# A fused Mamba block and mixture of experts: side products at other places of the steps, and expert pairs dealt unevenly over the steps

### What does this kernel compute?

```python
def step(h, inp):                       # scan over 1024 positions, 16 states, 512 channels
    dt, bt, ct, xt = inp
    dA = jnp.exp(dt[:, :, None] * A[None])
    h = dA * h + dt[:, :, None] * bt[:, None, :] * xt[:, :, None]
    y = jnp.einsum('bds,bs->bd', h, ct) + D * xt
    return (h, y)
...
delta = jax.nn.softplus(jnp.einsum('bld,ed->ble', delta_in, dt_proj_w) + dt_proj_b)
...
return jnp.einsum('ble,de->bld', y * _silu(z), out_proj_w)
...
aff = jax.nn.sigmoid(logits)
top_v, top_i = jax.lax.top_k(aff, K)    # 8 of 32 experts for each token
...
shared = jnp.dot(silu(jnp.dot(x, Wg_s) + bg_s) * (jnp.dot(x, Wu_s) + bu_s), Wd_s) + bd_s
gate = silu(jnp.einsum('th,ehi->eti', x, Wg) + bg[:, None, :])
up = jnp.einsum('th,ehi->eti', x, Wu) + bu[:, None, :]
down = jnp.einsum('eti,eih->eth', gate * up, Wd) + bd[:, None, :]
routed = jnp.einsum('te,eth->th', w_full, down)
return (shared + routed).reshape(b, s, h)
...
xn = _layernorm(x, axis=-1)
x = x + mamba(xn, ...) + ffn(xn, ...)   # x: (4, 1024, 256)
```

### What does the change do?

`SHARE` gives each of the 16 steps of a chunk a weight, by which the pairs are dealt: 5 in step 8, 6 in steps 3, 4, 12 and 13, 9 in step 10 and 8 in the others; the dealing ends one step earlier. The first half of `out0` moves from place (2, 3) to (2, 2), behind `yT3`, and its second half from (3, 1) to (2, 3). `sh_up` joins `sh_gate` at (5, 2), with its VectorE product. `convolve(2)` joins `convolve(1)` at (8, 1). The two halves of the product `dt3` move from (13, 1) and (13, 2) to (13, 3) and (14, 1); with them `take_dt(3)` goes to (14, 1), the third exp to (13, 3), the fourth to (14, 2) ahead of the log, `softplus_back(2)` to (14, 1), and the corrections of GpSimd are called in twos, at (12, 2) and (14, 1). The order of the fixed work within a step stays. `in_proj` and `shared` are called once for each half of the contraction, both at one place, with the same matmuls. The hunks that are left out only rewrite loops and conditions.

```diff
 ALL_STEPS = CHUNKS * NS
 SPREAD_PER_STEP = 8
 FIRST_MOE = 38
+SHARE = (8, 8, 8, 6, 6, 8, 8, 8, 5, 8, 9, 8, 6, 6, 8, 8)
 GU_COLS = 4 * NI
 W_COLS = GU_COLS + DM
 W_RING = 6
 X_RING = 4
 COL_RING = 8
-LAST_MOE = 122
+LAST_MOE = 121
 U_SLOTS = 8
 
 
 def pairs_in(n):
 
-    span = LAST_MOE - FIRST_MOE
-    at = min(max(n - FIRST_MOE, 0), span)
-    upto = min(max(n + 1 - FIRST_MOE, 0), span)
-    return list(range(at * PAIRS // span, upto * PAIRS // span))
+    def before(step):
+        return sum(SHARE[m % NS] for m in range(FIRST_MOE, min(step, LAST_MOE)))
+    here = [before(step) * PAIRS // before(LAST_MOE) for step in (n, n + 1)]
+    assert here[1] - here[0] <= 2
+    return list(range(*here))
 
 
 def wait(eng, semaphore, value):
...
 
 
         SIDE = {
-            (0, 1): ("own", "Dx0"), (0, 2): ("own", "Dx1"), (0, 3): ("own", "Dx2"), (1, 1): ("own", "Dx3"),
-            (1, 2): ("post", "yT0"), (1, 3): ("post", "yT1"), (2, 1): ("post", "yT2"), (2, 2): ("post", "yT3"),
-            (3, 1): ("post", "out0"), (3, 3): ("post", "out1"),
-            (4, 1): ("own", "z0"), (4, 2): ("own", "z1"), (4, 3): ("own", "z2"), (5, 1): ("own", "z3"),
-            (5, 2): ("own", "sh_gate"), (5, 3): ("own", "sh_up"),
-            (6, 1): ("pre", "xnT0"), (6, 2): ("pre", "xnT1"), (6, 3): ("pre", "wT"),
-            (7, 1): ("pre", "x0"), (7, 2): ("pre", "x1"), (7, 3): ("pre", "x2"), (8, 1): ("pre", "x3"),
-            (10, 2): ("pre", "bc"), (10, 3): ("pre", "bcT"),
-            (11, 2): ("pre", "dt0"), (12, 1): ("pre", "dt1"), (12, 3): ("pre", "dt2"), (13, 2): ("pre", "dt3"),
-            (15, 3): ("pre", "duT0"), (15, 4): ("pre", "duT1"), (15, 5): ("pre", "duT2"), (15, 6): ("pre", "duT3"),
+            (0, 1): [("own", "Dx0")], (0, 2): [("own", "Dx1")], (0, 3): [("own", "Dx2")], (1, 1): [("own", "Dx3")],
+            (1, 2): [("post", "yT0")], (1, 3): [("post", "yT1")], (2, 1): [("post", "yT2")],
+            (2, 2): [("post", "yT3")], (2, 3): [("post", "out0")], (3, 3): [("post", "out1")],
+            (4, 1): [("own", "z0")], (4, 2): [("own", "z1")], (4, 3): [("own", "z2")], (5, 1): [("own", "z3")],
+            (5, 2): [("own", "sh_gate"), ("own", "sh_up")], (6, 1): [("pre", "xnT0")], (6, 2): [("pre", "xnT1")],
+            (6, 3): [("pre", "wT")], (7, 1): [("pre", "x0")], (7, 2): [("pre", "x1")], (7, 3): [("pre", "x2")],
+            (8, 1): [("pre", "x3")], (10, 2): [("pre", "bc")], (10, 3): [("pre", "bcT")], (11, 2): [("pre", "dt0")],
+            (12, 1): [("pre", "dt1")], (12, 3): [("pre", "dt2")], (14, 1): [("pre", "dt3")],
+            (15, 3): [("pre", "duT0")], (15, 4): [("pre", "duT1")], (15, 5): [("pre", "duT2")],
+            (15, 6): [("pre", "duT3")],
         }
         SHIFT = {"post": -1, "own": 0, "pre": 1}
...
 
             table = {
-                (3, 1): [("post", add_out(0))], (4, 2): [("post", add_out(1))],
-                (8, 1): [("pre", gate_x(0))], (8, 2): [("pre", gate_x(1))],
-                (9, 1): [("pre", gate_x(2))], (9, 2): [("pre", gate_x(3))],
-                (12, 2): [("pre", softplus_rest(0))], (13, 1): [("pre", softplus_rest(1))],
-                (13, 2): [("pre", softplus_rest(2))], (14, 1): [("pre", softplus_rest(3))],
+                (3, 1): [("post", add_out(0))], (4, 2): [("post", add_out(1))], (8, 1): [("pre", gate_x(0))],
+                (8, 2): [("pre", gate_x(1))], (9, 1): [("pre", gate_x(2))], (9, 2): [("pre", gate_x(3))],
+                (12, 2): [("pre", softplus_rest(0)), ("pre", softplus_rest(1))],
+                (14, 1): [("pre", softplus_rest(2)), ("pre", softplus_rest(3))],
             }
 
             def spread(at):
...
 
             table = {
                 (0, 1): [("own", take_Dx(0))], (0, 2): [("own", take_Dx(1))], (0, 3): [("own", take_Dx(2))],
-                (1, 1): [("own", take_Dx(3))],
-                (3, 1): [("post", take_out(0))], (3, 3): [("post", take_out(1))],
+                (1, 1): [("own", take_Dx(3))], (3, 1): [("post", take_out(0))], (3, 3): [("post", take_out(1))],
                 (4, 1): [("own", tanh_z(0))], (4, 2): [("own", tanh_z(1))], (4, 3): [("own", tanh_z(2))],
-                (5, 1): [("own", tanh_z(3))], (5, 2): [("own", shared_tanh)],
-                (6, 1): [("pre", take_xnT(0))], (6, 2): [("pre", take_xnT(1))], (6, 3): [("pre", take_wT)],
-                (7, 1): [("pre", take_x(0))], (7, 2): [("pre", take_x(1))],
-                (7, 3): [("pre", take_x(2)), ("pre", tanh_conv(0))],
+                (5, 1): [("own", tanh_z(3))], (5, 2): [("own", shared_tanh)], (6, 1): [("pre", take_xnT(0))],
+                (6, 2): [("pre", take_xnT(1))], (6, 3): [("pre", take_wT)], (7, 1): [("pre", take_x(0))],
+                (7, 2): [("pre", take_x(1))], (7, 3): [("pre", take_x(2)), ("pre", tanh_conv(0))],
                 (8, 2): [("pre", take_x(3)), ("pre", tanh_conv(1))], (8, 3): [("pre", tanh_conv(2))],
-                (9, 2): [("pre", tanh_conv(3))],
-                (10, 2): [("pre", take_bc)], (10, 3): [("pre", take_bcT)],
-                (11, 2): [("pre", take_dt(0))], (11, 3): [("pre", softplus_exp(0))],
-                (12, 1): [("pre", take_dt(1))], (12, 2): [("pre", softplus_exp(1))], (12, 3): [("pre", take_dt(2))],
-                (13, 1): [("pre", softplus_exp(2))], (13, 2): [("pre", take_dt(3))], (13, 3): [("pre", softplus_exp(3))],
-                (14, 2): [("pre", softplus_ln)],
-                (15, 3): [("pre", take_duT(0))], (15, 4): [("pre", take_duT(1))], (15, 5): [("pre", take_duT(2))],
-                (15, 6): [("pre", take_duT(3))],
+                (9, 2): [("pre", tanh_conv(3))], (10, 2): [("pre", take_bc)], (10, 3): [("pre", take_bcT)],
+                (11, 2): [("pre", take_dt(0))], (11, 3): [("pre", softplus_exp(0))], (12, 1): [("pre", take_dt(1))],
+                (12, 2): [("pre", softplus_exp(1))], (12, 3): [("pre", take_dt(2))],
+                (13, 3): [("pre", softplus_exp(2))], (14, 1): [("pre", take_dt(3))],
+                (14, 2): [("pre", softplus_exp(3)), ("pre", softplus_ln)], (15, 3): [("pre", take_duT(0))],
+                (15, 4): [("pre", take_duT(1))], (15, 5): [("pre", take_duT(2))], (15, 6): [("pre", take_duT(3))],
             }
 
             def make_uT(n, t):
...
 
             table = {
                 (1, 2): [("post", yz(0))], (1, 3): [("post", yz(1))], (2, 1): [("post", yz(2))],
-                (2, 2): [("post", yz(3))],
-                (4, 1): [("own", gate_z(0))], (4, 2): [("own", gate_z(1))], (4, 3): [("own", gate_z(2))],
-                (5, 1): [("own", gate_z(3))], (5, 2): [("own", shared_silu)], (5, 3): [("own", shared_times_up)],
-                (7, 2): [("pre", convolve(0))], (8, 1): [("pre", convolve(1))], (8, 2): [("pre", convolve(2))],
-                (9, 1): [("pre", convolve(3))],
+                (2, 2): [("post", yz(3))], (4, 1): [("own", gate_z(0))], (4, 2): [("own", gate_z(1))],
+                (4, 3): [("own", gate_z(2))], (5, 1): [("own", gate_z(3))],
+                (5, 2): [("own", shared_silu), ("own", shared_times_up)], (7, 2): [("pre", convolve(0))],
+                (8, 1): [("pre", convolve(1)), ("pre", convolve(2))], (9, 1): [("pre", convolve(3))],
                 (12, 1): [("pre", softplus_back(0))], (12, 3): [("pre", softplus_back(1))],
-                (13, 2): [("pre", softplus_back(2))], (14, 1): [("pre", softplus_back(3))],
-                (14, 3): [("pre", softplus_sum)],
+                (14, 1): [("pre", softplus_back(2)), ("pre", softplus_back(3))], (14, 3): [("pre", softplus_sum)],
                 (15, 1): [("pre", delta_x(0))], (15, 2): [("pre", delta_x(1))],
             }
 
...
-                def work(tgt):
-                    begin(name, tgt)
-                    for k in range(KM):
-                        at = (2 * i + k) * NI
-                        mm = pe.matmul(p_side[:, :], shared_w[:, at:at + NI], xnT[:, k, :],
-                                       start=(k == 0), stop=(k == KM - 1))
-                    mm.then_inc(S["filled"], 1)
+            def in_proj(name, m, k):
+                def work(tgt):
+                    if k == 0:
+                        begin(name, tgt)
+                    mm = pe.matmul(p_side[:, :], in_w[:, k, m * P:(m + 1) * P], xnT[:, k, :],
+                                   start=(k == 0), stop=(k == KM - 1))
+                    if k == KM - 1:
+                        mm.then_inc(S["filled"], 1)
+                return work
+
+            def shared(name, i, k):
+                def work(tgt):
+                    if k == 0:
+                        begin(name, tgt)
+                    at = (2 * i + k) * NI
+                    mm = pe.matmul(p_side[:, :], shared_w[:, at:at + NI], xnT[:, k, :],
+                                   start=(k == 0), stop=(k == KM - 1))
+                    if k == KM - 1:
+                        mm.then_inc(S["filled"], 1)
...
 
             table = {
```

(77 more changed lines are left out.)

### What did one profiled run look like?

The page is one execution under the profiler, slowest core; times in us unless marked ns, Lnnn a source line. Parts: engine busy times, 40 slices in busy tenths (PEclk is TensorE's granted clock), DMA queues, the critical chain, the costliest instruction groups (busy, mean ns, idle before and its releaser), DMA issues. The chain is left out here.

```text
span 2092.8 us, 30446 instructions
## 1 busy us (share of the span) xinstructions
PE 1661.5 (79%) x9804; PEld 1279.7 (61%) x9804; DVE 1332.3 (64%) x1894; ACT 1178.3 (56%) x2106; POOL 910.2 (43%) x790
## 2 busy tenths in 40 slices
PE   7774765787488888988789879798897988979886
PEld 4443443655366667766577656676676766668664
DVE  4536875778577566566665665566655566556684
ACT  1323755566466566566664666656666566655671
POOL 1123778677851353334433344333443334433330
PEclk9576977898799999999999999999999999989997
DMA  4434333343233556766666656667665766657672
GB/s 172 147 128 162 116 114 114 123 135 114 91 114 82 129 126 154 158 139 140 138 144 135 146 126 139 135 148 157 136 146 124 165 139 131 141 121 165 141 146 46
DMA packets 249547, 278.76 MB, mean 133 GB/s; under 512 B 99069, under 2 KB 201950, under 8 KB 248414
## 3 DMA queue, kind: packets, MB, share of 16 engines
q1 hardware_dynamic: 189214, 187.89, 33.1%
q0 software_dynamic: 60176, 88.94, 21.2%
HBM read 178.19 MB, written 107.05 MB: 136 GB/s over the span
## 5 line engine op out<-in xcount | busy, mean ns | idle before, releaser
L1386 PE MATMUL p_u<-ident,u_area 128*128 128x128 f32 x2048 | 343.2, 295 | 305.5 <-ACT u_area L759 276.3
L1124 DVE SCALAR_TENSOR_TENSOR y<-p_h,bcT,y 128x512 f32<-128x512 f32 x512 | 374.9, 732 | 323.5 <-PE p_h L1376 322.7
L542 POOL DMA_INDIRECT out_y<-y_rows,token_of x144 | 230.0, 1597 | 742.6 <-ACT y_rows L787 675.1
L1386 PEld LDWEIGHTS p_u<-ident,u_area 128*128 128x128 f32 x2048 | 254.0, 151 | 404.5 <-ACT u_area L759 337.4
L768 ACT ACTIVATE decay_sb<-delta,a_neg 128x512 f32<-128x512 f32 x512 | 363.5, 716 | 90.8 <-DVE h L1114 90.3
L1114 DVE TENSOR_TENSOR_SCAN h<-decay_sb,h_kept,p_u 128x512 f32<-128x512 f32 x256 | 325.8, 1273 | 70.1 <-ACT decay_sb L768 35.6
L1114 DVE TENSOR_TENSOR_SCAN h<-decay_sb,p_u 128x512 f32<-128x512 f32 x256 | 310.0, 1211 | 85.3 <-ACT decay_sb L768 75.4
L759 ACT ACTIVATE u_area<-du,bcT 128x512 f32<-128x512 f32 x512 | 361.3, 713 | 0.4
L1413 PE MATMUL p_gu<-area 128*128 128x128 f32 x2304 | 325.1, 285 | 0.0
L1376 PE MATMUL p_h<-ident,h 128*128 128x128 f32 x2048 | 305.1, 285 | 2.5 <-DVE h L1114 2.4
L1413 PEld LDWEIGHTS p_gu<-area 128*128 128x128 f32 x2304 | 285.2, 195 | 18.8 <-issue 3.1
(11 more groups left out here) (172 smaller groups left out, 1828.7 us busy)
## 6 DMA issues: line engine op xcount, KB each, us to landing
area<-in_expert_w SPq DMA_DIRECT2D x288, 384.0 KB, 4.2
row_ring<-slot_store SPq DMA_DIRECT2D x144, 256.0 KB, 4.7
x_row<-row_store SPq DMA_DIRECT2D x8, 580.0 KB, 6.6
slot_store<-spare_row SPq DMA_DIRECT2D x1, 4640.0 KB, 17.5
row_ring<-row_store SPq DMA_DIRECT2D x8, 580.0 KB, 4.9
w_col<-slot_store SPq DMA_DIRECT2D x288, 0.5 KB
odd_sum<-spare_row SPq DMA_DIRECT2D x1, 4224.0 KB, 29.1
area<-in_x SPq DMA_DIRECT2D x8, 512.0 KB, 5.1
```

What stands on the lines that cost most here:

```text
L542: pool.indirect_dma_start((io["out"], odd_sum)[j][:, :], bass.IndirectOffsetOnAxis(ap=token_of[:, k, j:j + 1].bitcast(U32), axis=0), y_row ...
L1124: dve.scalar_tensor_tensor(out=tile, in0=p_h[t % 2][:, :], scalar=bcT[c % 2][:, t, NS + s:NS + s + 1], in1=tile, op0=ALU.mult, op1=ALU.add ...
L1386: mm = pe.transpose(p_u[g % 2][:, t * P:(t + 1) * P], u_area[:, slot, g * P:(g + 1) * P], ident[:, :])
```

### How long did it take before?

| | before |
|---|---|
| median of three runs | 2098.64 us |
| profiled execution, its own time | 2094.58 us |
| its span in the trace | 2092.8 us |
| TensorE busy | 1661.5 us (79%) |
| VectorE busy | 1332.3 us (64%) |
| ScalarE busy | 1178.3 us (56%) |
| GpSimd busy | 910.2 us (43%) |
| granted TensorE clock, mean | 0.908 of full speed |

### What was expected?

TensorE's queue was taken to mostly set the pace. Removed wait -14, softplus chain +20 and dealing -20 us summed to -14 us, from 2098 to 2084 us, between 2050 and 2120.

### Faster or slower?

Run time went up by 0.69%.

The kernel after took 2115.01 us (median of 8 runs, 2113.6 to 2119.53) against 2101.77 us of the kernel before in the same session: a ratio of 1.0069, 95% interval 1.0048 to 1.0090. It is slower; 2084 us and a gain had been forecast. The profiled execution took 2115.34 us, its span is 2113.2 us.

What follows compares the result with a forecast made beforehand.

Steps and rivals of the forecast that it cites:

- Where TensorE's idle time is: Over a middle 16-step chunk: TensorE is busy 232 of 274 us, and the change can only win from its 42 us idle.
- A wait of 1.96 us in step 13 goes away: Moving the fourth dt product to step 14 removes TensorE's 1.96 us wait for u_area: 14 us less over seven chunks.
- The softplus chain costs 3 us per chunk: Step 14: both GpSimd corrections in a row and a late fourth exp add 3 us per chunk, 20 us in seven.
- these first two terms: The removed wait behind the last dt product, -14 us, and the longer softplus chain in step 14, +20 us.
- The joined shared products and the early output product cost nothing: Gate and up together, and yT3 with the first output product: TensorE waits about as long as now, no change.
- The dealing fills light steps: Pairs moved from side-heavy to light steps fill TensorE time and shorten waits: 4 us per chunk, 20 us less over five.
- VectorE's work in a light step with one pair: 1-pair steps without big side products are bound by VectorE at 8.6 us, where TensorE has about 7.5 us of work.
- The strongest way to a slower end: Step 14: held VectorE delays gating and scans by half a step, about 8 us per chunk; the kernel takes 2120 us.

### Why was the prediction wrong?

The change took 13 us more (ratio 1.0069), where 14 us less had been forecast. The main cause is the new places of the side work: with the pairs dealt evenly as before they cost 1.12 per cent (2117.77 us). Put alone into the kernel before, the softplus chain of steps 13 and 14 cost 0.59 per cent (2109.19 us), the joined convolutions and the joined shared products 0.42 (2104.9 us), the early output product 0.13 with an interval that holds zero (2100.29 us). The new dealing alone cost 0.33 per cent (2102.93 us). Both together cost less than the sum: the new places cost 1.12 with the old dealing and 0.36 on top of the new one (1.0069 against 1.0033), and the new dealing cost 0.33 at the old places and took 0.43 away at the new ones (1.0069 against 1.0112). Which of the places carries the cost in the full change is not shown: with the softplus chain put back there the ratio was 1.0075, with the early output product put back 1.0071, and the joined products were not put back.

**Where TensorE's idle time is.** The prediction took TensorE's queue for the pace, with 42 us of idle in a chunk of 274. That was right as far as it went: most of the costs that were found are waits of that queue, work that stands ahead of its transposes, and a lower clock.

**A wait of 1.96 us in step 13 goes away, 14 us less in seven chunks.** This step failed. In chunks 2 to 6 TensorE still waited 1.30 us with the side product gone, because ScalarE makes that `u_area` behind a copy of an expert pair's turned tokens, for which it waits on TensorE itself (0.93 us): 0.7 us were won, not 2. Only in chunks 0 and 1, without pairs, did the wait go away.

**The softplus chain costs 3 us per chunk, 20 us in seven.** The mechanism was right: GpSimd's two corrections stand behind one another and the fourth exp comes late, so TensorE's wait in step 14 grew from 7.64 to 10.29 us and ScalarE's wait for GpSimd's last subtract from 1.71 to 3.84. What the prediction missed is that the size hangs on the dealing. Steps 13 and 14 together, by the pairs in steps 12 and 13, in chunks 3 to 6 of the traces of nine kernels (before, after and the seven variants):

| pairs in steps 12, 13 | chain at old places, us (cases) | at new places, us (cases) |
|---|---|---|
| 1, 1 | 30.2 (2) | 30.0 (2) |
| 2, 1 | 33.7 (2) | 34.3 (2) |
| 1, 2 | 34.2 (10) | 35.7 (8) |
| 2, 2 | 38.0 (6) | 40.0 (4) |

With two pairs in step 13 the new chain costs 1.5 to 2.0 us, with one pair 0.6 at most. With one, ScalarE waits 1.88 us for GpSimd and TensorE 8.32; with two, 3.84 and 10.29. The even dealing puts two pairs into step 13 of all four chunks, the new one of only two. So the chain cost 0.59 per cent with the even dealing, while putting it back in the full change gave nothing that can be told apart (ratio 1.0075, interval 1.0052 to 1.0099, against 1.0069). The sum of these first two terms had been put at 6 us; the chain alone, with the even dealing, cost 12 (0.59 per cent of 2097). Steps 13 and 14 account for 8.4 us of it in chunks 3 to 6; the rest lies elsewhere, and part of it goes with the clock (below).

Two more things make the chain long, in chunk 4 of the kernel after. VectorE's product ahead of the last correction began while GpSimd was at the one before, and took 1.39 us; the one that met nothing took 0.42. This is no cost of the new order over the whole run: 2 of the 32 such products met a GpSimd product in the kernel after, 9 in the kernel before. The Trainium skill, page "SBUF — State Buffer", section "Terms", says that VectorE and GpSimd share a pair of ports that one of them holds for a whole instruction while the other is blocked. By that rule operations of the two that fall together take longer, and the trace agrees: the 14 convolution products that met a GpSimd product took 2.58 us on average in the kernel after, the 82 others 0.75.

ScalarE needs another table for the log and goes back behind it, 1.28 us each way, in both kernels alike. The Trainium skill, page "ScalarE activation tables: per-element evaluation and per-set limits", section "What a function is on this engine", gives 1283 ns for such a load; the trace agrees with it, 1283 ns on average over the eight loads ahead of the log.

**The joined shared products and the early output product cost nothing.** This failed, and the joined convolutions had no term in the sum at all. For the shared products the wait itself was forecast well: the up product waits 2.23 us for VectorE's read, where TensorE waited 2.05 for `u_area`. What was left out is that its four matmuls then stand ahead of the transposes into `p_u` that the scan needs: with the joined products alone in the kernel before, step 5 of chunk 2 took 14.4 us for 12.2. In step 8 of that chunk six convolution products in a row kept VectorE from the next scan for 6.70 us, and the step took 22.0 us for 19.4. In chunks 3 to 6 of the same trace nothing was lost.

For the output product, the prediction carried the reading of step 5 of chunk 4 over to step 2 without a row of its own. In chunk 1, without pairs, it came behind a wait of 1.86 us in place of 0.61, the granted clock fell to its lower level (0.53 over 6.5 us), and its last eight matmuls took 3.62 us for 1.89. In the full change step 2 of chunk 1 took 13.6 us for 8.5, and step 3 gave back only 0.4. With this product alone put back, chunk 1 took 192.1 us for 198.1; but the same product alone in the kernel before lengthened chunk 1 by 1.5 us only (step 2 by 3.7), so its price is not a fixed one; in that kernel the first matmuls behind the wait still ran at full pace. In its chunks 3 and 5, with pairs, step 2 grew by 2.0 us and step 3 gave the 2.0 us back. The shared products and the convolutions were only run as one part (0.42 per cent); how it divides between them was not tried.

**The dealing fills light steps, 20 us less.** This was wrong in sign for the kernel before, where the dealing alone cost 0.33 per cent; on top of the new places it gained 0.43 per cent, about 9 us for the forecast 20. The prediction priced a step by its sum of work, as though a pair taken out of a full step gave its time back there. It also put VectorE's work in a light step with one pair too high, at 8.6 us: steps without pairs, with the same four scans and four additions, took 7.1 us, and a pair's two products add 0.8. The time of the step behind a step with one or two pairs, in chunks 3 to 6 of five kernels (before, the new dealing alone, and each of the three parts of the places alone):

| pairs are in step | next step with 1, us (cases) | with 2, us (cases) | steps of four chunks with 2 pairs, before and after |
|---|---|---|---|
| 4 | 18.4 (7) | 17.1 (13) | 3, 1 |
| 8 | 14.3 (8) | 15.7 (12) | 3, 0 |
| 7 | 16.6 (8) | 20.5 (12) | 2, 4 |
| 11 | 12.7 (4) | 17.2 (16) | 3, 4 |

A second pair costs nothing in step 4 and 1.5 us in step 8, and 3.9 and 4.5 us in steps 7 and 11. The new weights took pairs from the first two and gave them to the last two. These four are not the whole account: pairs also left steps 3, 12 and 13, where the second pair is worth 3.3, 3.7 and 5.4 us (two cases with one pair behind the last), and went into steps 0, 1, 5, 9, 10, 14 and 15. Reckoned by such averages over all 16 steps, an estimate, the nine pairs that left save 20 us, the eleven that came cost 27, and chunk 7 gives 6.5 us back for its two pairs fewer. So by its pairs the dealing comes out near nothing, where 20 us had been forecast, and not at a loss.

Step 4 has three of the z products, and step 8 a wait of 4.00 us of TensorE for u_area behind ScalarE's x and tanh work, which stayed 4.00 us with a pair less, as the timeline of TensorE in chunk 4 shows (kernel before, two pairs in the step; kernel after, one):

```profile
1213.93 1.12 PE L1386 MATMUL p_u<-ident,u_area 128*128 128x128 f32 x4 [4.00 <-ACT u_area L759]
```

```profile
1233.45 0.66 PE L1389 MATMUL p_u<-ident,u_area 128*128 128x128 f32 x4 [4.00 <-ACT u_area L756]
```

Why a pair in step 4 costs nothing was not followed further. What the pairs leave open goes with the clock: in chunks 3 to 6 the stretches at the lower level grew from 90.9 to 118.5 us with the dealing alone (123.9 in the full change), and TensorE was busy 16.6 us more for two more pairs that are worth about 8. The dealing and the places offset each other in part: by the trace of chunks 3 to 6 the dealing alone added 17.4 us, the places alone 9.7, both 19.4. The table of steps 13 and 14 shows one piece of that; the rest was not isolated.

**The clock had no term in the sum.** The kernel before by itself, in the 28 executions beside the experiments, took 2091.4 us at a mean granted clock of 0.911 and 2107.7 at 0.904, about 1.7 us for each 0.001 over all 28. By this, an estimate from the means of the executions, some 13 of the 20 us that the new places cost with the even dealing go with their lower clock (0.901 for 0.909), and 7 of the 13 us of the softplus chain (0.904 for 0.908). No run here changed the clock alone, so what lowered it, and how much of the loss it made by itself, stays open.

**The strongest way to a slower end** that had been named, VectorE held in step 14 for about 8 us per chunk and 2120 us in all, was near the measured 2115 us by chance, and its size was too large: VectorE was held 5.11 us there, and in chunks 3 to 6 steps 13 and 14 grew by 2 us at most.

### What carries over to other kernels?

A wait that a side product seems to cause goes away with the product only if the awaited buffer would have been ready earlier; look at what its maker does just before it, not at the product. Where two products are joined, ask what stood between them in the queue: here the transposes that the scan needed came behind the second product. Price a unit of movable work by how much the trace's own steps differ with and without it, since a second pair changed the next step by anything from -1.3 to 5.4 us; and where a product is put behind a round trip to another engine, look for the stretch with the least other work, because a wait is bare there and may lower the clock for what follows.

### What was not expected of the hardware?

Of the 96 convolution products of the kernel after, 14 met a product of GpSimd and took 2.58 us on average against 0.75, so these few made up 36 of the 98 us that VectorE spent on them (12 did in the kernel before, at 1.67 us). It is the dealing that makes the difference, and not the joined convolutions: VectorE spent 94.9 us on these products with the new dealing alone, 82.6 with the new places alone and 83.1 before. And 27.6 us more at TensorE's lower clock level came from only another dealing of the same pairs, with a mean granted clock over the four chunks of 0.94 for 0.96.
